# A router folded into the attention products, squares on ScalarE, normalisation on GpSimd

## The diff under test

The centred router matrix is folded ahead into the other operands: its product with the input matrix gives nine more columns of `wiT` (eight logits and a mean), its product with the context gives nine more columns of the depooled table, and the router itself gives eight more for the residual's own part. The attention's products then leave mean and logits beside the row. The second turning, its copies and the `route` products are gone. The second variance comes from squares that ScalarE sums, and GpSimd normalises the rows ahead of its scatters. The choice of a batch is made in the next batch, its placing too. Counts are copied to SBUF in 16 bits ahead of the one-hot comparison, and the slot marks are laid out with the tokens innermost. Small loads are issued by ScalarE, and the head's preparations stand in another order.

```diff
--- before.py
+++ after.py
...
-        p_bc = ps[:, 0:2, :].rearrange("p h (b q) -> p (h b) q", q=2 * P)
+        p_bc = ps[:, 0:2, 0:B // 2 * NQE].rearrange("p h (b q) -> p h b q", q=NQE)
...
-        p_dp = [ps[:, 2 + i, :].rearrange("p (a d) -> p a d", a=2) for i in range(2)]
+        p_dp = ps[:, 2:4, 0:NV]
...
 
-            def along(x, n):
-                return x.unsqueeze(2).to_broadcast([P, KJ, n])
+            def over(x, n):
+                return x.unsqueeze(1).to_broadcast([P, n, KJ])
 
             lo, by_id = hot_lo[b % 2], hot_id[b % 2]
-            eng.tensor_tensor(lo[:, :, :], iota_h[:, :].unsqueeze(1).to_broadcast([P, KJ, P]),
-                              along(at[:, b, 0, :], P), ALU.is_equal).then_inc(hot_ready, 1)
-            eng.tensor_tensor(by_id[:, :, :], iota_h[:, 0:ET].unsqueeze(1).to_broadcast([P, KJ, ET]),
-                              along(at[:, b, 1, :], ET), ALU.is_equal).then_inc(hot_ready, 1)
+            eng.tensor_tensor(lo[:, :, :], iota_k[:, :, :], over(at[:, b, 0, :], P), ALU.is_equal)\
+               .then_inc(hot_ready, 1)
+            eng.tensor_tensor(by_id[:, :, :], iota_k[:, 0:ET, :], over(at[:, b, 1, :], ET), ALU.is_equal)\
+               .then_inc(hot_ready, 1)
             eng.wait_ge(hot_ready, 3 * b + 2)
-            by_k = by_id[:, :, :].rearrange("p (k j) c -> p k j c", k=TOP_K)
+            by_k = by_id[:, :, :].rearrange("p c (k j) -> p c k j", k=TOP_K)
             eng.tensor_tensor(by_k, by_k,
-                              token_v[:, b, :].unsqueeze(1).unsqueeze(3).to_broadcast([P, TOP_K, J, ET]),
+                              token_v[:, b, :].unsqueeze(1).unsqueeze(1).to_broadcast([P, ET, TOP_K, J]),
                               ALU.mult).then_inc(hot_ready, 1)
 
...
-                sp.dma_start(gcol[:, :], g_res.rearrange("(c p) -> p c", p=P)).then_inc(small_in, 16)
-            sp.dma_start(wi[:, :, :], w_in.rearrange("(c p) d -> p c d", p=P)).then_inc(small_in, 16)
             for a, n in ((0, P), (1, NQB)):
                 sp.dma_start(cx[0:n, a, :, :],
                              ctx_in[:, a * P:a * P + n, :].rearrange("b q d -> q b d")).then_inc(ctx_in_sem, 16)
-            sp.dma_start(g_bc[:, :], g_init[0:D].partition_broadcast(P)).then_inc(small_in, 16)
-            sp.dma_start(wr[:, :, :], w_r.rearrange("(c p) e -> p c e", p=P)).then_inc(small_in, 16)
-            sp.dma_start(b_row[:, :], b_in.rearrange("(a d) -> a d", a=1)).then_inc(small_in, 16)
...
-            pool.wait_ge(small_in, SMALL)
-            pool.wait_ge(ctx_in_sem, 32)
-            for a in range(2):
-                pool.tensor_tensor(wcx[:, a, :, :], cx[:, a, :, 0:D],
-                                   g_bc[:, :].unsqueeze(1).to_broadcast([P, B, D]), ALU.mult).then_inc(weighed, 1)
...
+            def normalise2(b):
+
+                pool.wait_ge(norm_ready, b + 1)
+                for j in range(b * J, (b + 1) * J):
+                    pool.tensor_scalar(hn[:, j, :], xs[:, j, :], s2[:, j:j + 1], n2[:, j:j + 1],
+                                       ALU.mult, ALU.add).then_inc(xf_ready, 1)
+
             def scatter_first(b):
                 pool.wait_ge(sidx_ready, b + 1)
-                pool.wait_ge(xf_ready, J * (b + 1) if b + 1 < B else J * B - J // 2)
-                if b + 1 == B:
-                    pool.wait_ge(xf_rest_ready, J // 2)
                 for j in range(J):
+                    pool.wait_ge(xf_ready, b * J + j + 1)
                     pool.indirect_dma_start(
                         first_slots, bass.IndirectOffsetOnAxis(ap=first_at[:, b, j:j + 1], axis=0),
                         hn[:, b * J + j, :], None, bounds_check=CHUNKS[FIRST][1] - 1, oob_is_err=False,
                     ).then_inc(scattered[b], 16)
 
             for b in range(B):
+                normalise2(b)
                 scatter_first(b)
 
...
+                act.dma_start(wr[:, :, :], w_r.rearrange("(c p) e -> p c e", p=P)).then_inc(small_in, 16)
+                for col, row in ((gcol, g_res), (icol, g_init[0:D]), (bcol, b_in)):
+                    act.dma_start(col[:, :], row.rearrange("(c p) -> p c", p=P)).then_inc(small_in, 16)
+            act.dma_start(wi[:, :, :], w_in.rearrange("(c p) d -> p c d", p=P)).then_inc(small_in, 16)
+            act.dma_start(b_row[:, 0:D], b_in.rearrange("(a d) -> a d", a=1)).then_inc(small_in, 16)
+            act.dma_start(g_bc[:, :], g_init[0:D].partition_broadcast(P)).then_inc(small_in, 16)
...
             for k in range(KD):
-                act.activation(wiT[:, k, :], p_wiT[:, k, :], ACT.Copy, scale=gcol[:, k:k + 1]).then_inc(wiT_ready, 1)
+                act.activation(wiT[:, k, 0:D], p_wiT[:, k, :], ACT.Copy, scale=gcol[:, k:k + 1]).then_inc(wiT_ready, 1)
+            act.wait_ge(m_done, 1)
+            for k in range(KD):
+                act.activation(wiT[:, k, D:NV], p_m[:, k, :], ACT.Copy, scale=gcol[:, k:k + 1]).then_inc(wiT_ready, 1)
+            act.activation(wiT[:, :, NV:NW], wrx[:, :, 0:E], ACT.Copy).then_inc(wiT_ready, 1)
...
+            def spread(g):
+
+                act.wait_ge(m2_ready, g + 1)
+                for i in range(2):
+                    j = 2 * g + i
+                    act.activation(hn[:, j, :], xs[:, j, :], ACT.Square, bias=m2[:, j:j + 1],
+                                   accum_out=dev2[:, j:j + 1]).then_inc(squared, 1)
...
+                if g + 2 < G:
+                    copy_h(g + 2)
+                if g + 1 < B:
+                    table_high(g + 1)
+                    copy_counts(g + 1)
+                    if g == 0:
+                        root1(1)
+                    table_middle(g + 1)
+                if g + 3 == G - PAIRS:
+                    act.wait_ge(filled, 16)
+                if g >= 1 and g + 3 < G:
+                    normalise1(g + 3)
+                if g:
+                    spread(g - 1)
+                if b + 1 < B and b and m == 0:
                     root1(b + 1)
...
+            for a, n in ((0, P), (1, NQB)):
+                for b in range(B):
+                    for c in range(KD):
+                        mm = pe.matmul(p_w8[0:n, a, b, :], cxT[:, b, c, a * P:a * P + n], gwr[:, c, :],
+                                       start=(c == 0), stop=(c == KD - 1))
+                mm.then_inc(w8_done, 1)
...
                 for i in range(2):
-                    o = p_x[m % 2][:, i, :]
-                    for k in range(KD):
-                        pe.matmul(o, hT[:, m % 2, i, k, :], wiT[:, k, :], start=(k == 0), stop=False)
+                    o = p_x(g)[:, i, :]
+                    pe.matmul(o[:, 0:NW], hT[:, g % 2, i, 0, :], wiT[:, 0, :], start=True, stop=False)
+                    if m == 0 and i == 0:
+                        pe.wait_ge(onehot_ready, 2 * (b + 1))
+                        pe.wait_ge(table_ready, 2 * (b + 1))
                     hot = onehot[:, b, :, :].rearrange("p a (s j) -> p a s j", j=J)[:, :, :, 2 * m + i]
                     for part in (0, 2, 3):
-                        pe.matmul(o, hot[:, 0, :], table[:, b, part, :], start=False, stop=False)
-                    mm = pe.matmul(o, hot[0:SPLITS * TAIL, 1, :], table[0:SPLITS * TAIL, b, 1, :],
-                                   start=False, stop=True)
+                        pe.matmul(o[:, 0:NV], hot[:, 0, :], table[:, b, part, :], start=False, stop=False)
+                    pe.matmul(o[:, 0:NV], hot[0:SPLITS * TAIL, 1, :], table[0:SPLITS * TAIL, b, 1, :],
+                              start=False, stop=False)
+                    mm = pe.matmul(o[:, 0:NW], hT[:, g % 2, i, 1, :], wiT[:, 1, :], start=False, stop=True)
...
-            def route(b, m):
-                pe.wait_ge(fT_ready, PAIRS * b + m + 1)
-                for i in range(2):
-                    for k in range(KD):
-                        mm = pe.matmul(p_lg[b][:, 2 * m + i, :], fT[:, m % 2, i, k, :], wr[:, k, :],
-                                       start=(k == 0), stop=(k == KD - 1))
-                if m == PAIRS - 1:
-                    mm.then_inc(logits_done, 1)
...
+            G = PAIRS * B
+            for g in range(G):
+                b, m = g // PAIRS, g % PAIRS
+                attend(g)
+                if g + 2 < G:
+                    turn(g + 2)
+                if g + 1 < B:
+                    depool(g + 1)
+                    count(g + 1)
+                if b and m == 3:
+                    offsets(b - 1)
+                if g in (PAIRS * 2 + 1, PAIRS * 3 + 1):
+                    tabulate(b - 2)
...
             def hot_rows(b):
 
-                dve.wait_ge(cnt_done, b + 1)
+                dve.wait_ge(cnt_read, b + 1)
                 for a in range(2):
-                    dve.tensor_scalar(onehot[:, b, a, :], p_cnt.rearrange("p h s -> p (h s)"), 1.0, patch1[:, a:a + 1],
-                                      ALU.max, ALU.is_equal).then_inc(onehot_ready, 1)
```

(201 more changed lines are left out.)

418 lines of the change are left out of this document (195 added, 223 removed).

## What the kernel has to compute

```python
# first half: x + depool(rmsnorm(layernorm(x)) @ W_in.T + b_in, rmsnorm(ctx))
h = rmsnorm(embeds, g_res)                       # embeds = layernorm(x), (4, 1024, 256)
h = jnp.einsum('bld,ed->ble', h, W_in) + b_in
h_patch = rmsnorm(patch_embeds, g_init)          # ctx, (4, 154, 512); its first 256 columns are used
# _hnet_depool: s = decayed running sum of h_patch over the patches (associative_scan);
# plug = number of patch boundaries (cumsum of patch_lens) up to this token, less 1
return depool[jnp.arange(bsz)[:, None], plug] + h
# second half: x + moe(layernorm(x)), TOP_K = 2, E = 8, cap = 1280
logits = jnp.clip(xf @ Wr, -CLAMP, CLAMP)
top_v, top_i = jax.lax.top_k(logits, K)
m = jnp.max(top_v, axis=-1, keepdims=True)
expv = jnp.exp(top_v - m)
top_p = expv / (jnp.sum(expv, axis=-1, keepdims=True) + 1e-12)
pos = jnp.sum(jnp.cumsum(oh.astype(jnp.int32), axis=0) * oh, axis=-1) - 1
kept = pos < cap
xe = jnp.zeros((E, cap + 1, D), x.dtype).at[experts, pos_safe].set(xf[tokens])[:, :cap]
h = jax.nn.silu(jnp.einsum('ecd,edf->ecf', xe, W1)) * jnp.einsum('ecd,edf->ecf', xe, W3)
ye = jnp.einsum('ecf,efd->ecd', h, W2)
out = jnp.zeros((T, D), x.dtype).at[tokens].add(wk[:, None] * yp)
```

## Baseline

| what | before |
|---|---|
| time, median of 3 runs | 771.32 us (771.14 to 773.14) |
| profiled execution | 771.03 us, span 769.3 us |
| busy: PE, DVE, ACT, POOL | 702.6, 465.3, 281.8, 376.5 us |
| busy in 140 to 769 us: PE, DVE, ACT, POOL | 598.65, 353.71, 215.80, 321.23 us |
| first expert matmul | 156.54 us |
| POOL scatters of first rows (L607) | 32, mean 1288 ns |
| mean granted TensorE clock | 0.954 of full speed |

### One profiled run, no edit

One profiled execution on the slowest core, in us unless ns is written; L12 is line 12 of the kernel. 1 busy time (PEld: TensorE's weight loads), 2 busy tenths in 40 slices (PEclk: granted clock), 3 DMA queues, 4 the chain that ended last, 5 costly groups with the idle time before them and its releaser, 6 DMA issues. The chain is left out here.

```text
span 769.3 us, 11683 instructions
## 1 busy us (share of the span) xinstructions
PE 702.6 (91%) x3812; PEld 608.3 (79%) x3813; DVE 465.3 (60%) x945; ACT 281.8 (37%) x585; POOL 376.5 (49%) x347
## 2 busy tenths in 40 slices
PE   2697997677899999999999999999999999999994
PEld 1355886676788998889789988988999789889883
DVE  7759698693446644557556447456574466465572
ACT  3633664132234332523434225235233334242260
POOL 5516055466541754137648440657465317566552
PEclk9589899588999999999999999999999999999998
DMA  7601322407212231132142220422422232221110
GB/s 247 243 1 55 110 87 103 128 5 249 69 58 75 93 117 62 29 143 97 62 149 90 81 65 3 164 95 53 163 95 77 36 122 82 76 36 43 55 34 26
DMA packets 38553, 68.80 MB, mean 89 GB/s; under 512 B 12685, under 2 KB 25876, under 8 KB 37500
## 3 DMA queue, kind: packets, MB, share of 16 engines
q1 hardware_dynamic: 25324, 40.34, 14.9%
q0 software_dynamic: 13200, 28.10, 12.6%
HBM read 53.13 MB, written 23.59 MB: 100 GB/s over the span
## 5 line engine op out<-in xcount | busy, mean ns | idle before, releaser
L822 ACT ACTIVATE sg<-ps 128x384 f32<-128x384 f32 (+3 forms) x160 | 83.7, 523 | 330.3 <-PE ps L1023 330.3
L641 POOL DMA_INDIRECT out_dram<-part,put x80 | 81.6, 1020 | 236.7 <-DVE part L1438 214.7
L1057 PE MATMUL ps<-w_use,act_h 128*128 128x512 f32 (+1 forms) x536 | 194.6, 403 | 2.4 <-DVE act_l L1405 1.6
L1417 DVE TENSOR_TENSOR hm<-sg,ps 128x384 f32<-128x384 f32 (+3 forms) x160 | 95.1, 595 | 161.3 <-ACT sg L822 159.0
L1059 PE MATMUL ps<-w_use,act_l 128*128 128x256 f32 (+1 forms) x536 | 151.6, 283 | 0.0
L1021 PE MATMUL ps<-xl_short,w_use 128*128 128x384 f32 (+2 forms) x384 | 127.4, 332 | 7.2 <-DVE hm L1417 3.2
L1022 PE MATMUL ps<-xh_short,w_use 128*128 128x384 f32 (+2 forms) x384 | 126.1, 328 | 0.0
L1023 PE MATMUL ps<-xh_short,w_use 128*128 128x384 f32 (+2 forms) x384 | 126.1, 328 | 0.0
L1057 PEld LDWEIGHTS ps<-w_use,act_h 128*128 128x128 f32 (+1 forms) x536 | 100.9, 188 | 28.6 <-issue 4.1
L1405 DVE TENSOR_TENSOR act_l<-hm,act_h 128x384 fp32r<-128x384 f32 (+3 forms) x160 | 121.0, 756 | 1.5
L1021 PE MATMUL ps<-xl_long,w_use 128*128 128x512 f32 x256 | 101.6, 397 | 2.6 <-PEq L1075 1.8
(11 more groups left out here) (211 smaller groups left out, 895.6 us busy)
## 6 DMA issues: line engine op xcount, KB each, us to landing
stage_up<-in_L_ffn_W_dram SPq DMA_DIRECT2D x34, 512.0 KB, 5.3
stage_down<-in_L_ffn_W_dram SPq DMA_DIRECT2D x14, 512.0 KB, 4.6
xs<-in_x_dram SPq DMA_DIRECT2D x4, 1024.0 KB, 11.0
out_dram<-xs SPq DMA_DIRECT2D x4, 1024.0 KB, 4.0
token_rows<-hn SPq DMA_DIRECT2D x4, 1024.0 KB, 6.8
rows<-token_rows,take POOLq DMA_INDIRECT x83, 2.8
part<-out_dram,put POOLq DMA_INDIRECT x80, 2.8
out_dram<-part,put POOLq DMA_INDIRECT x80, 2.4
```

The costliest lines, as they stand in the source:

```text
L641: pool.indirect_dma_start(out_rows, bass.IndirectOffsetOnAxis(ap=put[:, at_col:at_col + 1], axis=0), part[c][:, t, :], None, bounds_check= ...
L822: act.activation(sg[f % 2][:, 0:n], p_g[f % 2][:, 0:n], ACT.Silu).then_inc(sg_ready, 1)
L1057: pe.matmul(p_y[t % 2][0:m, :], act_h[:, f, ts], w2_use[:, f, :, :].rearrange("p h d -> p (h d)"), start=(f == 0), stop=False)
L1417: dve.tensor_tensor(hm[f % 2][:, 0:n], sg[f % 2][:, 0:n], p_u[f % 2][:, 0:n], ALU.mult)\
```

## A guess before measuring

Before the first expert matmul at 156.5 us, VectorE and GpSimd were taken to alternate as the limit. That matmul starting 25 us earlier, less 9 to 10 us waiting for rows, gains about 15 us: 756 us, range 746 to 767.

## On the chip

Run time went up by 1.3%.

The changed kernel took 781.8 us (median of 4 runs, 780.69 to 785.95), the kernel before 772.23 us beside it. The ratio is 1.0133, with a 95% interval of 1.0091 to 1.0175: about 10 us slower, where about 15 us faster had been forecast. The executions of one kernel spread by some 5 to 10 us here, so small differences are read from medians and from profiled executions together.

A forecast was written before the change was run, and what follows sets the result against it.

The forecast's parts named there:

- Each later batch 3 to 4 us shorter, 10 to 12 in all: Attention batches after the first: work leaving VectorE makes each 3 to 4 us shorter, last residual 10 to 12 us earlier, near 119 us.
- The first attention at about the same time: Head of the kernel: the first attention was expected at about the same time as before, despite a longer head.
- About 12 us from the last residual to the first expert matmul instead of 26.4: Between attention and experts: only the last batch's choice and placing remain, about 12 us instead of 26.4; matmul near 131 us.
- TensorE waits some 9 us for GpSimd's rows inside the first expert: First expert: GpSimd's in-order scatters and normalisations, from near 85 us, end near 152 us, delaying row fetches; 9 to 10 us given back.
- The slow case that was named: GpSimd normalisations take 2 us each beside VectorE, attention starts 8 us later, fetches come 10 us later: 780 us; chance of slower 0.08.

## Review

### Why the prediction was wrong

The main cause, stated first: the change put the slot tables of the first two batches between attentions in TensorE's queue. A slot table is 16 small products that turn VectorE's marks into the list of tokens by slot. The first table waited 3.41 us for its marks and held up an attention whose operands were ready; the second waited for nothing and took 2.5 us there. With these two tables alone put back behind the last attention the kernel took 772.99 us instead of 781.8, within 0.2% of the kernel before (772.16 beside it). With the offsets (small products that sum the choice's counts) moved one attention later as well it took 771.5, which the spread doesn't separate from 772.99.

That is what one edit takes back. Counted by stretches, the changed kernel lost 14.9 us up to the end of the first batch and 4.3 in the other three, where a gain of 10 to 12 had been forecast, and it gained 12.9 behind the last residual.

- **Each later batch 3 to 4 us shorter, 10 to 12 in all: wrong, and the step that decided.** It was reckoned from the work that leaves VectorE. That work did leave: a one-hot pass fell from 1.28 to 0.48 us. But the later three batches took 69.0 us instead of 64.7. Both engines are bound to each other by the order in which TensorE waits for the choice's totals and the marks. With only the tables moved the three batches took 61.4 us, with tables and offsets moved 56.8 to 58.3 in different kernels. So a gain of 6 to 8 us was there, less than the 10 to 12 of the sum, and the order had eaten it. The sum had no term for the tables and offsets in TensorE's queue, neither for their duration nor for what stands behind them.
- **The first attention at about the same time: wrong.** The first residual came 7.3 us later. VectorE stood 7.8 us for a product behind the last small load, with the first comparison and the first statistics queued behind it. Putting those two ahead of the wait brought the first residual forward by 4.3 us in the profiled executions; the other 3 us lie in the longer chain of preparations and were not isolated. Alone it took 780.1 us, which the spread doesn't separate from 781.8; on top of TensorE's order it took the time from 771.5 to 767.48.
- **The first batch wasn't in the sum at all.** It took 28.2 us instead of 20.6. One depooling more stands in it, and the third one waited 1.35 us for weighed context, followed by a stretch at a granted clock of 0.50, that is 1.2 GHz. With the context weighed ahead, on top of the other two edits, that wait is gone and the batch took 25.3 us; the kernel took 764.48, which the spread doesn't separate from the 767.48 without it. The other 4.7 us stay open, but for the depooling (3.2 us by its rows).
- **About 12 us from the last residual to the first expert matmul instead of 26.4: right, within 1.4 us.** It was 13.4. The second turning, the router's products and the choice and placing of the third batch are gone from there. This is the change's own gain, 12.9 us.
- **TensorE waits some 9 us for GpSimd's rows inside the first expert: wrong.** GpSimd's work took about what the sum says (0.55 us a normalisation, but 1.09 for the last eight beside VectorE's marks; 1.3 us a scatter with its issue). It began later: the first normalisation at 96.0 us, not near 85, and the first scatter at 108.2, as the queue stood idle for the choice. The last scatter ended at 182.3 us instead of 152 (in the kernel before at 170.5 and not 167, as one scatter took 4.48 us). Yet the fetch of rows did not wait for it, and TensorE's wait for the rows was 4.22 us, where the kernel before had 5.73. The three stretches behind the first expert matmul lost 4.2 us, not 9 to 10.
- **The slow case that was named, 780 us, comes near the 781.8 by luck.** It had the head right (8 us later; 7.3 measured). It also had normalisations of 2 us, and they took 0.55 to 1.09; the later batches, where the forecast gain was lost, are not in it.

Rows of the kernel before and then of the changed kernel, from their timelines, show the wait for rows. In each pair the first row is the first fetch of rows, the second TensorE's turning of those rows.

```profile
176.25 0.99 POOL L622 DMA_INDIRECT rows<-token_rows,take  x1 [5.77 <-DMA token_rows<-gates]
...
184.81 1.54 PE L993 MATMUL ps<-ident,rows 128*128 128x128 f32 x6 [5.73 <-DMA rows<-token_rows,take]
```

```profile
183.98 1.00 POOL L648 DMA_INDIRECT rows<-token_rows,take  x1 [1.65 <-DVE take L1439]
...
191.20 1.54 PE L1035 MATMUL ps<-ident,rows 128*128 128x128 f32 x6 [4.22 <-DMA rows<-token_rows,take]
```

Before, GpSimd stood idle 5.77 us for the gates; after, 1.65 us for the list that says which rows to take. That list is made in a fixed step of the first expert, so the fetch follows the first expert matmul by about 21 us in nearly every kernel here, and a shorter front passes on to the end. Only where GpSimd was held longer (14.61 us for the last eight normalisations, with the marks as before) did its queue add to that: 25.2 us, and TensorE then waited 10.4 us for the rows, which is the mechanism that had been forecast. Each of the two tables in the first expert also takes more of TensorE: 16 products in 2.4 us, from start to the next product, instead of 0.58.

So the idea behind the change is sound here and its placing was not: with three re-orderings that remove no work the same computation took 764.48 us, a ratio of 0.988 (0.9826 to 0.9933) to the kernel before. Even then the last residual came at 130.20 us, no earlier than before (130.18): what the later batches gained (7.6 us) the head and the first batch took back, and all of the profit is the shorter way from the last residual to the first expert matmul, less 4.3 us behind it.

### What to carry to other kernels

When work is moved into an engine's queue, ask what stands behind it and what it waits for, not only how long it takes: two tables of 2.5 us cost 8.8 us, because the first waited for another engine and held ready work back with it. Price a re-ordered start as a chain of its own, and put whatever needs no late input ahead of the first wait. And before charging a side engine's longer queue to the end, look at what it waits for now; slack there may already be larger than what is added.

### What the runs showed of the hardware

- Reading operands 32 bytes apart makes small products slow: with the marks' tokens innermost, the 16 products of a table take 2.4 us, and with them packed 0.58 us, at a granted clock of 1.00 in both. Both operands are 32 bytes apart here, so which of them costs the time was not isolated. The strided table is no slower at the lower clock: 2.47 us at 0.50 (from 112.90 us) and 2.48 at 1.00 (from 136.85 us). The Trainium skill, "SBUF — State Buffer", section "Door 1: The DMA port swizzle", says that SBUF is read in lines of 16 bytes and that an access which crosses to a new line pays; the trace agrees. The same layout halves VectorE's time for the marks (1.22 instead of 2.27 us for the larger one), and the kernel with the packed marks was 8 us slower in all.
- VectorE and GpSimd can slow each other by a multiple of an instruction's own time. Eight normalisations on GpSimd took 4.4, 8.7 or 14.6 us, by the marks beside them, and two comparison passes on VectorE 0.86 or 3.73 us, the latter beside GpSimd's splitting of weights.
- The granted clock in the records is not the whole story of TensorE's speed at the start: in the changed kernel it stands at 1.00 from 35 to 45 us, yet the depooling products take 1.22 us a pair there and 0.71 us at 52 us.
